# A four-block transformer kernel: the opening, the carried norm and the last chunk of its three narrow attentions rearranged

**Profiler page.** One profiled execution on the slowest core, in us unless ns is written; L12 is line 12 of the kernel. 1 busy time (PEld: TensorE's weight loads), 2 busy tenths in 40 slices (PEclk: granted clock), 3 DMA queues, 4 the chain that ended last, 5 costly groups with the idle time before them and its releaser, 6 DMA issues. The chain is left out here.

```text
span 910.6 us, 16394 instructions
## 1 busy us (share of the span) xinstructions
PE 835.3 (92%) x5920; PEld 596.8 (66%) x5921; DVE 428.3 (47%) x894; ACT 351.9 (39%) x785; POOL 180.1 (20%) x206
## 2 busy tenths in 40 slices
PE   6988889999999899999989789999999889998997
PEld 5646656677776467777648466765687567675786
DVE  5545766777852512222249676761104566722011
ACT  2245633444533023323324764444151434432342
POOL 0530002445600034444300002000000200001232
PEclk9988979999997799999999999999999989987999
DMA  9021100000002967311142002671000153303111
GB/s 301 10 30 20 20 1 1 1 1 2 1 1 58 261 188 206 84 51 43 40 119 64 0 1 35 152 181 53 1 1 1 29 100 82 98 1 108 36 52 36
DMA packets 80141, 56.21 MB, mean 62 GB/s; under 512 B 53254, under 2 KB 73256, under 8 KB 80076
## 3 DMA queue, kind: packets, MB, share of 16 engines
q1 hardware_dynamic: 71644, 41.26, 18.8%
q0 software_dynamic: 4416, 9.84, 3.9%
q10 hardware_dynamic: 4016, 4.23, 1.4%
HBM read 45.96 MB, written 9.35 MB: 61 GB/s over the span
## 5 line engine op out<-in xcount | busy, mean ns | idle before, releaser
L79 PE MATMUL banks<-con 128*128 128x512 f32 (+1 forms) x220 | 102.6, 581 | 2.9 <-DVEq L2201 1.4
L1911 PE MATMUL banks<-moe_wu,moe_xf 96*128 x256 | 89.1, 492 | 1.6 <-ACT moe_xf L2019 0.8
L1911 PEld LDWEIGHTS banks<-moe_wu,moe_xf 96*128 96x128 f32 x256 | 46.1, 190 | 29.8 <-issue 2.1
L79 PEld LDWEIGHTS banks<-con 128*128 128x128 f32 x220 | 42.3, 207 | 30.3 <-issue 26.8
L154 ACT ACTIVATE ln_sq<-x 96x544 f32<-96x544 f32 x32 | 21.0, 655 | 98.8 <-DVE x L146 98.8
L2216 DVE TENSOR_TENSOR moe_hid<-banks,moe_gs 128x384 f32<-128x384 f32 x32 | 17.8, 557 | 73.6 <-PE banks L1911 73.6
L679 PE MATMUL banks<-x,a_wqkv 96*96 96x272 f32 x192 | 51.5, 413 | 0.0
L1155 DVE TENSOR_TENSOR a_kx<-a_k,con 96x1632 f32<-96x1632 f32 x24 | 44.2, 1849 | 3.7 <-ACT a_k L957 3.4
L2073 POOL DMA_INDIRECT moe_xs<-moe_x_rows,moe_taken x32 | 31.3, 979 | 73.8 <-PE banks L1895 50.4
L164 PE MATMUL banks<-ln_sq,con 96*96 96x272 f32 x128 | 36.5, 409 | 6.2 <-ACT ln_sq L154 6.1
L679 PEld LDWEIGHTS banks<-x,a_wqkv 96*96 96x96 f32 x192 | 31.9, 171 | 13.5 <-issue 2.8
(11 more groups left out here) (412 smaller groups left out, 1744.4 us busy)
## 6 DMA issues: line engine op xcount, KB each, us to landing
moe_wu<-in_moe_up SPq DMA_DIRECT2D x16, 576.0 KB, 4.7
f_w<-in_f_e SPq DMA_DIRECT2D x10, 576.0 KB, 8.1
moe_wd<-in_moe_down SPq DMA_DIRECT2D x16, 288.0 KB, 6.1
patch_px<-in_patches SPq DMA_DIRECT2D x4, 768.0 KB, 9.6
a_vt<-a_v_rows SPq DMA_DIRECT2D x72, 36.0 KB
a_v_rows<-a_vtok SPq DMA_DIRECT2D x24, 96.0 KB, 1.9
f_wu<-in_f_up SPq DMA_DIRECT2D x4, 576.0 KB
f_wd<-in_f_down SPq DMA_DIRECT2D x4, 576.0 KB
```

Source lines behind the costliest of these rows:

```text
L79: self.nc.tensor.matmul(self.ps[bank][:, 0:width], self.ident, self.con[:, 0:width], start=True, stop=True)
L1911: last = nc.tensor.matmul(ps[2 + 2 * p + u][:, 0:BW], xf[0:KU[a], p, a], wu[0:KU[a], bass.ds(e, 1), a, u * BW:(u + 1) * BW].rearrange("p e ...
```

**Timings so far.**

- time, median of 3: 911.37 us (897.27 to 914.16)
- the profiled execution: 912.47 us, span 910.6 us, mean granted TensorE clock 0.952
- TensorE matmul busy: 835.3 us (92% of the span)
- VectorE, ScalarE busy: 428.3 us (47%), 351.9 us (39%)
- `a0`: 39.5 to 143.8 us of the span
- `a2`: 550.5 to 619.3 us
- `a3`: 710.8 to 806 us
- last scores to last output projection, start to start: `a0` 123.7 to 141.8 us, `a2` 602.9 to 617.3 us, `a3` 785.1 to 802.6 us

**Reference program.**

```python
q, k, v = (x @ qkv_w.T + qkv_b) split into 12 heads of 16      # x = layernorm(h)
q = rms_norm(q, q_norm_w)                                      # a0 only
k = rms_norm(k, k_norm_w)                                      # a0 only
w = softmax(einsum('bhnd,bhmd->bhnm', q, k) / 4)
out = einsum('bhnm,bhmd->bhnd', w, v)
h = h + out @ proj_w.T + proj_b
```

**Patch.** In all three narrow attentions the first scores are moved directly behind the first keys and queries: in `a0` the four mean squares of the head norms use banks 7 and 0 in place of bank 6, and are laced into the query projections, and the eviction of the second chunk's values comes after the head norms. In `a2` the opening has no idle products left; in `a3` the states are projected ahead of the values, and their norm ahead of the keys. The carried norm is later: its mean is just ahead of the first scores (`a0`) or between the first two (`a2`), its variance behind the second chunk's keys, and VectorE's and ScalarE's parts go with them. In the loop, `values(c + 2)` comes later in `a0` and `a3`. The last chunk has a program of its own, with its second half in banks 4, 2 and 5, so that both halves can be turned and weighed one after the other; the next stage's first rms mean moves ahead into the third chunk (`a0`), the sum of the response taps on VectorE moves behind the last contexts, and of the idle products of the last chunk (seven 512-wide ones in `a2` and `a3`) one is left. The order of ScalarE's and VectorE's programs follows TensorE's.

```diff
--- before.py
+++ after.py
@@ -621,6 +621,14 @@
                     "q_spread", "qt_ready", "qt_moved", "gate_step"))
         scored = sem("scored")
         v_bank = ps[6]
+        G = GPC * NC
+        turn_bank = [ps[7]] * (G - 1) + [ps[4]]
+        ctx_bank = [ps[1]] * (G - 1) + [ps[2]]
+        ctx_turn_bank = [ps[7]] * (G - 1) + [ps[5]]
+        spare = 3 if quantum else 6
+
+        def head_bank(t):
+            return ps[6] if t >= 4 else ps[0] if t % 2 else ps[7]
...
-            def project_q(c):
-                for m in range(2):
+            def project_q(c, halves=(0, 1)):
+                for m in halves:
                     pe.wait_ge(qk_evicted, NT * c + m + 1)
                     project(c, 0, q_proj, m)
 
...
                 if c >= 2 and quantum:
-                    pe.wait_ge(xt_taken, 2 * (c - 2) + 1)
+                    pe.wait_ge(xt_taken, 2 * (c - 1))
                 elif c >= 2 and rms:
-                    pe.wait_ge(head_log, NT * (c - 1) + 2)
+                    pe.wait_ge(head_log, NT * c)
...
             def head_mean_square(t):
                 pe.wait_ge(head_sq, t + 1)
-                if t == 0:
-                    pe.wait_ge(v_taken, 4)
-                elif t % NT == 2 and NT < t < NT * (NC - 1):
-                    pe.wait_ge(v_taken, 2 * (t // NT + 2))
-                if t > 0:
+                if t >= NT and t % NT == 0:
+                    pe.wait_ge(v_taken, 2 * min(t // NT + 1, NC))
+                if t >= NT:
                     pe.wait_ge(head_log, t)
-                nc.tensor.matmul(ps[6][0:HD, 0:CW], env.head_mean, rsq[:, t % 2], start=True, stop=True).then_inc(head_ms, 1)
+                elif t >= 2:
+                    pe.wait_ge(head_log, t - 1)
+                nc.tensor.matmul(head_bank(t)[0:HD, 0:CW], env.head_mean, rsq[:, t % 2], start=True, stop=True).then_inc(head_ms, 1)
...
                 if quantum and g == 0:
-                    env.idle_products(2, 7)
+                    env.idle_products(1, 7)
                     pe.wait_ge(s_scaled, 2)
...
             def turn_inputs(g):
                 if g >= 1:
                     pe.wait_ge(xt_taken, g)
-                pe.wait_ge(v_taken, 2 * min(g // 2 + 2 + g % 2, NC))
+                if g % 2 == 0:
+                    pe.wait_ge(v_taken, 2 * min(g // 2 + 2, NC))
...
             def turn_weights(g):
                 pe.wait_ge(expd, g + 1)
-                if g % 2:
+                if g == G - 1:
+                    pe.wait_ge(shifted, g)
+                elif g % 2:
                     pe.wait_ge(pt_evicted, g)
                 elif g:
                     pe.wait_ge(ctx_evicted, 2 * g)
                 for f in range(2):
                     for a in range(2):
                         j = 2 * f + a
-                        last = nc.tensor.transpose(ps[7][0:HH * N, j * 128:(j + 1) * 128],
+                        last = nc.tensor.transpose(turn_bank[g][0:HH * N, j * 128:(j + 1) * 128],
                                                    p[:, g % 2, j * HH * N:(j + 1) * HH * N], env.ident)
...
-                if g >= 1:
+                if g == G - 1:
+                    pe.wait_ge(qk_evicted, NT * NC)
+                elif g >= 1:
                     pe.wait_ge(ct_scaled, g)
                 if g >= 1 and g % GPC == 0:
...
-                        last = nc.tensor.matmul(ps[1][SLOT * (i % 4):SLOT * (i % 4 + 1), o:o + HD],
...
                 pe.wait_ge(ct_scaled, g + 1)
-                if g % GPC == 0:
-                    pe.wait_ge(pt_evicted, g + 2)
+                if g == G - 1:
+                    pe.wait_ge(shifted, G)
+                elif g % GPC == 0:
+                    pe.wait_ge(pt_evicted, g + (1 if g == G - GPC else 2))
                 else:
                     pe.wait_ge(ctx_evicted, 2 * g)
...
-                        last = nc.tensor.transpose(ps[7][0:HD, j * 128:(j + 1) * 128], ct[:, g % 2, f, a * HD:(a + 1) * HD], env.ident)
+                        last = nc.tensor.transpose(ctx_turn_bank[g][0:HD, j * 128:(j + 1) * 128], ct[:, g % 2, f, a * HD:(a + 1) * HD], env.ident)
...
@@ -851,79 +866,98 @@
             pe.wait_ge(w_in, 16)
             if quantum:
                 pe.wait_ge(wo_in, 32)
+            if quantum:
+                states()
             values(0)
             if quantum:
-                states()
+                state_norms()
             project_k(0)
-            values(1)
-            for c in carried:
-                before.mean(pe, c)
-            if quantum:
-                env.idle_products(1, 7)
-                state_norms()
-            project_q(0)
-            for c in carried:
-                before.var(pe, c)
+            project_q(0, (0,))
             if rms:
                 head_mean_square(0)
+            project_q(0, (1,))
+            if rms:
                 head_mean_square(1)
+            values(1)
             if rms:
                 head_mean_square(2)
+                env.idle_products(1, 4)
                 head_mean_square(3)
-            env.idle_products(5 if rms else 2 if before is None else 1, 7)
+                env.idle_products(2, 4)
+                for c in carried:
+                    before.mean(pe, c)
             scores(0)
-            if rms:
-                env.idle_products(1, 7)
+            if not rms:
+                for c in carried:
+                    before.mean(pe, c)
             scores(1)
-            for c in range(NC):
-                more = c + 1 < NC
-                if more:
-                    project_k(c + 1)
-                elif first_rms is not None:
-                    first_rms.mean(pe, 0)
-                else:
-                    env.idle_products(2, 2)
+            for c in range(NC - 1):
+                project_k(c + 1)
+                if c == 0:
+                    for b in carried:
+                        before.var(pe, b)
                 if quantum:
                     turn_inputs(2 * c)
                 turn_weights(2 * c)
-                if rms and more:
+                if rms:
                     head_mean_square(NT * (c + 1))
-                if more:
-                    project_q(c + 1)
-                elif first_rms is not None:
-                    first_rms.mean(pe, 1)
-                else:
-                    env.idle_products(2, 2)
+                project_q(c + 1)
                 weigh(2 * c)
-                if rms and more:
+                if rms:
                     head_mean_square(NT * (c + 1) + 1)
                 turn_weights(2 * c + 1)
                 if c >= 1:
                     ln.mean(pe, c - 1)
-                if c + 2 < NC:
+                else:
+                    env.idle_products(1, 0, 256)
+                if rms:
+                    head_mean_square(NT * (c + 1) + 2)
+                elif quantum:
+                    turn_inputs(2 * c + 1)
+                elif c + 2 < NC:
                     values(c + 2)
-                elif not more:
-                    env.idle_products(1, 2)
-                if rms and more:
-                    head_mean_square(NT * (c + 1) + 2)
-                if quantum:
-                    turn_inputs(2 * c + 1)
+                else:
+                    pe.wait_ge(v_taken, 2 * NC)
+                    env.idle_products(2, 6)
                 turn_context(2 * c)
                 weigh(2 * c + 1)
-                if rms and more:
+                if rms:
                     head_mean_square(NT * (c + 1) + 3)
+                if rms or quantum:
+                    if c + 2 < NC:
+                        values(c + 2)
+                    elif first_rms is not None:
+                        first_rms.mean(pe, 0)
+                        env.idle_products(1, 2)
+                    else:
+                        pe.wait_ge(qk_evicted, NT * NC)
+                        env.idle_products(2, spare)
                 if c >= 1:
                     ln.var(pe, c - 1)
-                if more:
-                    scores(2 * c + 2)
+                scores(2 * c + 2)
                 turn_context(2 * c + 1)
                 if quantum:
                     turn_fidelities(c)
-                if more:
-                    scores(2 * c + 3)
-                else:
-                    env.idle_products(2, 2)
+                scores(2 * c + 3)
                 project_out(c)
+            if quantum:
+                turn_inputs(2 * L)
+            turn_weights(2 * L)
+            turn_weights(2 * L + 1)
+            ln.mean(pe, L - 1)
+            weigh(2 * L)
+            if quantum:
+                turn_inputs(2 * L + 1)
+            weigh(2 * L + 1)
+            if first_rms is not None:
+                first_rms.mean(pe, 1)
+            ln.var(pe, L - 1)
+            turn_context(2 * L)
+            turn_context(2 * L + 1)
+            if quantum:
+                turn_fidelities(L)
+            env.idle_products(1, spare)
+            project_out(L)
             if not left:
```

(198 more changed lines are left out.)

**Estimate beforehand.** TensorE's order was taken to bound the kernel, its program standing before a wait filled by idle products. Terms 7 + 3 + 1 + 3 + 0 + 2 = 16 us, counted as 13, gave 898 us; range 886 to 909 us.

**Outcome.** The kernel now needs 0.57% less time.

The changed kernel took 903.45 us in the median of 20 executions (894.89 to 915.89), the kernel before 910.37 us (20 executions); the ratio is 0.9943, 95% interval 0.9918 to 0.9969. Compared again, it took 909.09 us (12 executions) against 909.07 us (29): ratio 1.0048, 1.0007 to 1.0089. A ratio is taken over each kernel's executions within 1.5% of its own fastest, so it can differ from that of the medians of all, which are 0.9924 and 1.0000 here. So the change is worth between 0.6% less and 0.5% more time, where 13 us (1.5%) less was forecast. The first trace after is of an execution of 915.89 us, the second, of the same kernel, of one of 903.20 us; stages are compared by both. The second is faster than most of its kind: only 2 of its 12 executions had a mean granted clock of 0.952 or more, and their median is 0.943.

What follows compares the result with a forecast made beforehand.

Steps and rivals of the forecast that it cites:

- The first attention's opening: a0 up to its first scores: mean squares laced into the queries, 9 us saved, about 2 taken back by the carried norm's products.
- Its last chunk: a0's last chunk: loses the rms mean ahead of its weights and the wait between its halves, 3 us saved.
- The second attention: a2: opening 3 us earlier, 2 given back in its busy loop, last chunk 3 us saved by fewer idle products.
- The third attention's last chunk: a3's last chunk: 2 us saved.
- Its opening: a3's opening: tied to the gate, TensorE waits ahead of the keys; nothing gained or 1 to 2 us lost.
- the allowance behind them: Waits reappearing inside the chunks: the sum of 16 us saved counted as 13, so 898 us.
- the unlikely other side: TensorE's gaps in last chunks and a3's opening: half clock in three places, 5 us lost each, a0's chunks delayed; about 914 us.

**Why the prediction was wrong in size.**

The measured gain is 0.6% in one comparison and none in the other, where 13 us (1.5%) were forecast. **The main cause: the new order leaves TensorE with waits inside the chunks, and its clock is at the lower of its two levels, 1.2 GHz, for many microseconds from such a wait on.** In the first attention's second chunk TensorE waits 2.9 us for ScalarE's logarithm of a head norm, and 17 us of half clock begin in that wait in all three traces that have the changed program there. Filling this one wait with three useless products made that attention 7.3 us shorter (103.4 to 96.1 us) and took the 17 us of half clock away. With nearly all of its waits filled it took 89.8 us, and the kernel 897.5 us against 909.1 on one chip; but one of those filled waits, also 2.9 us long, was in the kernel before too.

What grew is the part of the first attention between its first scores and the last chunk's; before, then changed (us, busy time and instructions by engine, PEclk, DMA share, GB/s):

```profile
61.60:121.18 59.58, 51.10 (x568) 35.25 (x567) 36.97 (x55) 32.57 (x78) 0.00 (x0) 0.91 0.11 16
56.14:126.37 70.23, 60.76 (x576) 41.38 (x576) 38.05 (x57) 34.76 (x82) 2.92 (x2) 0.81 0.13 17
```

It is 10.7 us longer. The waits of TensorE in it add up to 8.4 us before and 9.5 us after; the half clock in it went from 10.6 to 27.3 us. So the waits' own length explains about 1 us, and the 16.7 us more of half clock, in which the same products take up to twice as long, up to 8.4 us: an estimate from these rows.

Term by term, forecast and measured (first trace after):

- The first attention's opening was to save 9 us, of which 2 would come back later. It saved 6.7 us (22.1 to 15.4), in part because it now runs all at full clock, where the kernel before had 6.8 us of half clock in it. The estimate missed that VectorE's spreads now run under GpSimd's products: with GpSimd's work put behind the spreads alone, the scores came 2.4 us earlier still.
- Its last chunk was to save 3 us and saved 5.2 (from its first scores to the end of the projection, 23.0 to 17.8 us); here luck helped, for the kernel before ran about 10 of those 23 us at half clock, behind the old wait of 2.9 us.
- The second attention was to save 3 us in its opening, give 2 back and save 3 in its last chunk. It saved 3.9 (11.3 to 7.4 us), gave 3.1 back and saved 3.1: 3.8 us in all (68.7 to 64.9) for the 4 forecast. Here TensorE waits 1.6 us at most at a time, and all traces show full clock; this step was right.
- The third attention's last chunk was to save 2 us and saved 3.3 (from the third output projection's start to the last one's end, 19.7 to 16.4). Its opening was put at nothing, at most 2 us lost: it lost 2.3 up to the first scores (14.2 to 16.5), by a wait of 3.6 us and 6.8 us of half clock, both in all five traces that have that order without filler. The forecast took the lateness of the gate as given and didn't ask for its cause, which is told below.
- These terms add up to 16.7 us in the first trace, where 16 were forecast. The failed step is the allowance behind them: "as waits reappear inside the chunks I count 13", three microseconds off 16. The middle of the first attention alone lost 10.7 us; with the waits filled it took 58.3 us. And with the third attention left as it was, the kernel was 5.4 us faster than with the whole change.

The forecast named this mechanism, but as the unlikely other side, and looked for it in the last chunks and the third attention's opening, where the fillers had been taken out. The costliest stretch lay where the values had been moved from: work that had filled VectorE's two spreads of 1.85 us. Which instruction a moved one had been covering was not asked. The price of such a hole stood in the trace of the kernel before: in the first attention's third chunk no values are left to project, and the same mean square waits as long, with 13.7 us of half clock from 117.5 us on:

```profile
118.24 1.19 PE L735 MATMUL banks<-a_rsq,con 96*96 96x272 f32 x2 [2.89 <-ACT a_rrs L992]
```

With the values put back alone the wait shrank to three of 0.7 to 1.0 us, but the attention was only 3.2 us shorter and kept 27.3 of its 30.7 us of half clock. It is shown, then, that filling the wait removes the stretch; it is not shown that moving the values is all that brought it. The kernel before had the same three short waits there (0.76, 0.97 and 0.67 us), and full clock.

In the median the changed kernel ran at a lower clock, 0.943 against 0.956 on the same chip. Lines through the executions of both kernels, read at a mean clock of 0.952, give 903.6 against 912.7 us, and by those lines 0.01 of clock is worth 6 to 8 us. So the 13 thousandths of clock weigh about as much as the 9 us gained. The 9 us are no gain at hand, since the lower clock is in part the change's own doing.

Open: why a wait of the same length is followed by such different stretches. The wait of 2.9 us in the first attention's third chunk was followed by 13.7 us of half clock before and by 3.4 or 6.8 us after; the third attention's wait of 2.1 us by 20.5 us in three of the five traces of its new order without filler and by none in the other two. Open too: why the first trace after had 19 us more of half clock outside the three stages, and why the two comparisons of the same two kernels differ by 1% (0.8% by the medians of all executions), beyond the lower median clock of the second (0.943 against 0.9485).

The Trainium skill, "TensorE: Matmul & The Clock Gate", section "HAM oscillation — how this bites in real kernels", says of a kernel with short bursts of products that the wait for DMA between bursts sends the engine back to half clock, so that the next burst starts slow. The traces here show the same behind waits for other engines of 1.5 to 3.6 us, though not behind each: the wait of 2.1 us had no half clock behind it in two traces of five.

**What to carry to other kernels.**

Before an instruction of the clocked engine is moved, ask what wait it was covering: the hole that it leaves can cost several times its length in half clock. After a reordering, read the granted clock stage by stage and look for the wait just ahead of each half-clock stretch; filling that one wait is a cheap test, and may be the repair. Look for such a wait in the trace of the kernel before, too: it shows what one costs. Where medians and clocks of two kernels differ, read both; a time at equal clock leaves out what the change does to the clock.

**What was not expected of the hardware.**

Half clock outlasted its cause: from 743.8 to 764.3 us of the first trace after, TensorE was busy for all 20.50 us, and the clock was 0.50 throughout. Other stretches in these kernels lasted 3.4, 6.8, 10.2, 13.7 or 17.1 us; what decides the length was not found.

VectorE and GpSimd slowed each other: a spread took 2.82 us under GpSimd's tensor products and 1.85 us without, a scaling 1.50 and 0.49 us, and a GpSimd product that took 1.27 us alone took 2.77 us. The Trainium skill, "GPSIMD Engine Reference", section "8. Key points", names such contention for VectorE instructions with two inputs in SBUF; the traces agree.

The same two engines may be why the third attention's gate is late. Two VectorE instructions on 4 and 1 elements per partition last 4.04 and 3.91 us, and end when GpSimd's two memsets do (718.9 us here); in all eight traces, of the kernel before too, the ends agree to 0.03 us. That VectorE is held by the memsets is argued from this, not tested: no run moved them. If it is so, these memsets, and not the gate's own arithmetic, set the wait of 3.6 us ahead of the state norm:

```profile
713.63 5.25 POOL L1183 MEMSET a_vt<- 108x3072 f32 x2
714.86 4.04 DVE L1273 TENSOR_SCALAR a_gated_mask<-con,a_gate 128x4 f32<-128x4 f32 x1
715.00 3.91 DVE L1274 TENSOR_SCALAR a_gate<-a_gate 128x1 f32<-128x1 f32 x1
```
